# A graph attention layer with residual and layer norm: another way to the last row tile's statistics, earlier range tests, and the last group stored in two parts

## The chip, the cores and the metric

The kernel runs on one core of a Trainium2 chip. The metric is device microseconds of one execution; lower is better. Engines are named as the profile names them: PE (TensorE matmul), PEld (its weight loads), DVE (VectorE), ACT (ScalarE), POOL (GpSimd) and SP (SyncE, which issues loads). A q behind a name (ACTq, POOLq) is that engine's sequencer: semaphore waits, branches and DMA issues.

## The reference

`x` is (8, 2048, 256) float32, `adj` is (8, 2048, 2048) int32 of zeros and ones.

```python
Wh = jnp.einsum('bnd,od->bno', h, W)
s1 = Wh @ a1; s2 = Wh @ a2
e = jax.nn.leaky_relu(s1[:, :, None] + s2[:, None, :], negative_slope=0.2)
e = jnp.where(adj > 0, e, -9e15)
h_prime = jnp.einsum('bij,bjd->bid', jax.nn.softmax(e, axis=-1), Wh)
x = _layernorm(x + h_prime, axis=-1)      # mean and variance over 256 columns, eps 1e-5
```

## The kernel before

The 8 x 2048 rows are 128 row tiles of 128 rows (`STEPS` = 128); four row tiles make a group (`GROUPS` = 32), loaded and stored as one. `run(group)` walks over the groups on every engine; each engine's order is written out by hand and the engines meet only at semaphores.

For step s, PE does 32 matmuls (`aggregate`, lines 478 and 479) over the 16 node tiles of the batch into one of two PSUM banks, and beside that the projections and transposes for later steps. The rest of a row tile is a chain over three engines:

- ACT `upper_half` (line 636) copies the upper half of the bank; DVE `Finish.halves` (line 782) adds the two halves, `divisor` (line 787) takes the reciprocal of the softmax denominator, and `residual` (line 795) writes columns 0 to 254 of `yb` with `sums`, the sum over them. A small DVE_READ_ACCUMULATOR follows it and writes `sums`. Column 255 of a whole group is copied by POOL (line 416).
- POOL forms `tot` (line 418) and the negated mean `nmu` (line 422); ACT `squares` (line 643) makes the sum of squared differences `ssq`, with a read of its accumulator behind it; POOL forms the variance plus epsilon `ve` (line 425), `rs` = `ve` to the power -0.5 (line 429) and `nb` = `nmu` * `rs` (line 432), which raises `rs_ok`.
- ACT `normalise` (line 650) scales the tile in place; after a group's fourth tile it issues the store of all four (line 654, 512 KB) on its own queue.

DVE `check` (lines 806 and 808) tests a group's four variances against two bounds, after `rs_ok` of the group's fourth tile. Behind the last group stand, on DVE, the last row tile's three operations, the last `check`, and the score test: a memset of `ones` (line 925), two comparisons over all of `qc` (lines 926 and 928), a reduction (line 931), a reduction of `ok` (line 932), their product (line 935). PE sums that over the partitions (line 543) and DVE writes `verdict` (line 937). SP, PE, DVE and ACT each load `verdict` and skip `general()`, a slow path that is not taken for these inputs. ACT waits, ahead of its verdict wait (line 711), until all stores have landed. All engines then meet at the end of the program (its instructions carry line 91).

Of the kernel before, what the change touches and what calls it, by code (L numbers as in the profile page):

```python
# [19 lines left out]
P = 128  # L20
ALPHA = 0.2
NEG_INF = -9.0e15
LN_EPS = 1e-5
# [44 lines left out]
def gat_kernel(nc, x, adj, W, a, out):  # L68
# [22 lines left out]
    with ExitStack() as ctx:  # L91
        def sb(name, shape, dt=F32):
            return ctx.enter_context(nc.sbuf_tensor(name, shape, dt))
# [41 lines left out]
        in_range = sb("in_range", [P, 2, STEPS, 2])  # L135
        verdict = sb("verdict", [P, 1], I32)
        ones = sb("ones", [P, P])
        zeros = sb("zeros", [P, R, 1])
        g_st = sb("g_st", [P, 16])
        spare = sb("spare", [P, 5])  # L140
# [42 lines left out]
        last_ok = sem("last_ok")  # L183
        wp_ok = sem("wp_ok")
        mean_ok = sem("mean_ok")
        sq_ok = sem("sq_ok")
        rs_ok = sem("rs_ok")
        o_ok = sem("o_ok")
# [1 line left out]
        ok_all_chain = sem("ok_all_chain")  # L190
        ok_ps = sem("ok_ps")
        verdict_ok = sem("verdict_ok")

        g_x_in = sem("g_x_in")
        g_xT_ps = sem("g_xT_ps")
# [189 lines left out]
        @block.gpsimd  # L385
        def _(pool):
            nc.gpsimd.memset(ident[:], 0.0).then_inc(ident_zero, 1)
            pool.wait_ge(ident_zero, 1)
            nc.gpsimd.affine_select(out=ident[:], in_=ident[:], compare_op=ALU.not_equal, fill=1.0, base=0,
                                    pattern=[[-1, P]], channel_multiplier=1).then_inc(ident_ok, 1)  # L390
            pool.wait_ge(consts_ok, 14)
            K = 3

            def four_words(X):

                wait(pool, ext_ok, X * 4 + 4)
                four = qc[:, bass.ds(X * 4, 4), :]
                nc.gpsimd.tensor_tensor(word_half[:, bass.ds(X * 4, 4), :, HIGH], four,
                                        down[:], ALU.mult).then_inc(hi_chain, 1)
                wait(pool, hi_chain, X + 1)  # L400
                nc.gpsimd.tensor_tensor(word_half[:, bass.ds(X * 4, 4), :, LOW], four,
                                        word_half[:, bass.ds(X * 4, 4), :, HIGH],
                                        ALU.subtract).then_inc(words_ok, 1)

            def group(b, gp, gpar, par):
                for c in range(4):
                    at = At(b, gp, gpar, c, par)
                    if c == 2 and at.proj:
                        four_words(at.G + 4)
                    slot, row, i = row_home(at.s)  # L410
                    s = at.s

                    if c == 0:
                        wait(pool, xr_in[slot], 32 * b + 16 * gp + 16)
                        wait(pool, stored[slot], 32 * b + 16 * gp + 16)
                        nc.gpsimd.tensor_tensor(yb[:, slot, :, D1:D], xr[:, slot, :, D1:D], zeros[:], ALU.add).then_inc(last_ok, 1)
                    wait(pool, y_ok, s + 1 + U0)
                    nc.gpsimd.tensor_tensor(tot[:, i:i + 1], sums[:, slot, row:row + 1], xr[:, slot, row, D1:D],  # L418
                                            ALU.add).then_inc(pool_chain, 1)
                    wait(pool, last_ok, at.G + 1)  # L420
                    wait(pool, pool_chain, s * K + 1)
                    nc.gpsimd.tensor_tensor(nmu[:, slot, row:row + 1], tot[:, i:i + 1], consts[:, 2:3],
                                            ALU.mult).then_inc(mean_ok, 1)
                    wait(pool, sq_ok, s + 1)
                    nc.gpsimd.tensor_scalar(ve[:, slot, row:row + 1], ssq[:, slot, row:row + 1], 1.0 / D, LN_EPS,  # L425
                                            ALU.mult, ALU.add).then_inc(pool_chain, 1)
                    wait(pool, o_ok, s - 1)
                    wait(pool, pool_chain, s * K + 2)
                    nc.gpsimd.tensor_tensor(rs[:, i:i + 1], ve[:, slot, row:row + 1], consts[:, 1:2], ALU.pow).then_inc(pool_chain, 1)  # L429
                    wait(pool, mean_ok, s + 1)  # L430
                    wait(pool, pool_chain, s * K + 3)
                    nc.gpsimd.tensor_tensor(nb[:, i:i + 1], nmu[:, slot, row:row + 1], rs[:, i:i + 1],  # L432
                                            ALU.mult).then_inc(rs_ok, 1)

            for X in range(GN):
                four_words(X)
            run(group)
# [140 lines left out]
        def _(act):  # L578
# [59 lines left out]
            def squares(r):  # L638
# [4 lines left out]
                nc.scalar.activation(sq[:], yb[:, slot, row], ACT.Square, bias=nmu[:, slot, row:row + 1],  # L643
                                     accum_out=ssq[:, slot, row:row + 1]).then_inc(sq_ok, 1)

            def normalise(r):

                slot, row, i = row_home(r)
                act.wait_ge(rs_ok, r + 1)
                nc.scalar.activation(yb[:, slot, row], yb[:, slot, row], ACT.Identity,  # L650
                                     bias=nb[:, i:i + 1], scale=rs[:, i:i + 1]).then_inc(o_ok, 1)
                if row == 3:
                    act.wait_ge(o_ok, r + 1)
                    act.dma_start(outf[bass.ds(r // R * GR, GR), :].rearrange("(c p) d -> p c d", p=P),
                                  yb[:, slot]).then_inc(stored[slot], 16)

            def first_batch():

# [36 lines left out]
            run(group)  # L695
            upper_half(STEPS - 1)
            normalise(STEPS - 2)
            squares(STEPS - 1)
            normalise(STEPS - 1)
            for i in range(2):  # L700
                act.wait_ge(stored[i], GROUPS // 2 * 16 + 16)

            def general():
                with act.Fori(0, B * NT) as k:
# [11 lines left out]
        def _(dve):  # L716
# [83 lines left out]
            def check(r):  # L800

                slot, row, i = row_home(r)
                if row < 3:
                    return
                dve.wait_ge(rs_ok, r + 1)
                nc.vector.scalar_tensor_tensor(out=ok[:, 0], in0=ve[:, slot], scalar=VAR_MIN, in1=ok[:, 0],
                                               op0=ALU.is_gt, op1=ALU.mult)
                nc.vector.scalar_tensor_tensor(out=ok[:, 1], in0=ve[:, slot], scalar=VAR_MAX, in1=ok[:, 1],
                                               op0=ALU.is_lt, op1=ALU.mult)

            def first_mask(slot):

# [71 lines left out]

            first_batch()

            def group(b, gp, gpar, par):
                for c in range(4):
                    at = At(b, gp, gpar, c, par)
                    s, n, m = at.s, at.s + 16, at.s + 4  # L890
                    rows = Finish(at)
                    pair = at.G * 2 + (c + 5) // 2
                    if at.fold:
                        fold(pair, pair % 2)
                    if rows.on:
                        rows.halves()
                    if at.xpose:
                        x_low(n + 1)
                    if rows.on:
                        rows.divisor()  # L900
                    if at.fold:
                        pack(pair, pair % 2)
                    if rows.on:
                        rows.residual()
                    if at.split:
                        unpack(c, at.G * 2 + 2 + c // 2, m)
                    if s > 2:
                        check(s - 3)
                    if at.split:
                        if c == 0:  # L910

                            wait(dve, s1_in[1 - gpar], 32 * b + 16 * gp + 16 * ((gpar + 1) // 2) + 16)
                        weights(c, m, 1 - gpar, (at.G + 1) // GN * GN)
                    if at.proj:
                        value_low(n)
# [3 lines left out]
            rows.halves()  # L919
            rows.divisor()  # L920
            rows.residual()
            check(STEPS - 1)

            flat = [in_range[:, i].rearrange("p s c -> p (s c)") for i in range(2)]
            nc.vector.memset(ones[:], 1.0).then_inc(ok_all_chain, 1)
            nc.vector.tensor_scalar(in_range[:, 0], qc[:], Q_MAX, None, ALU.is_lt).then_inc(ok_all_chain, 1)
            dve.wait_ge(ok_all_chain, 2)
            nc.vector.scalar_tensor_tensor(out=in_range[:, 1], in0=qc[:], scalar=Q_MIN, in1=in_range[:, 0],
                                           op0=ALU.is_gt, op1=ALU.mult).then_inc(ok_all_chain, 1)
            dve.wait_ge(ok_all_chain, 3)  # L930
            nc.vector.tensor_reduce(all_ok[:, 0:1], flat[1], AX_X, ALU.min).then_inc(ok_all_chain, 1)
            nc.vector.tensor_reduce(all_ok[:, 1:2], ok[:].rearrange("p k r -> p (k r)"), AX_X, ALU.min)\
              .then_inc(ok_all_chain, 1)
            dve.wait_ge(ok_all_chain, 5)
# [4 lines left out]
            def general():  # L939
                CH = 11  # L940

                for i in range(2):
                    dve.wait_ge(stored[i], GROUPS // 2 * 16 + 16)

                for i, free in enumerate((g_xT_ps, g_wh_ok, g_mask_ok, g_res_ok)):
                    nc.vector.memset(g_st[:, i:i + 1], 0.0).then_inc(free, 1)
# [83 lines left out]
```

## Time and profile before

| | |
|---|---|
| median of 3 runs | 839.0 us (837.35 to 839.17) |
| profiled execution, its own time | 838.9 us |
| its span in the profile | 837.1 us |
| PE busy | 805.8 us (96%) |
| DVE busy | 757.9 us (91%) |
| ACT busy | 628.2 us (75%) |
| POOL busy | 195.6 us (23%) |
| HBM | 231 GB/s over the span |

The span is the profiled stretch from the first to the last instruction; the execution's own time is 1.8 us longer. Busy shares are averages over the whole span: the last few microseconds, to which most of the edits belong, have to be read from rows of their own.

### The profile page before, as it was taken

To read this page: it belongs to the slowest core of one execution; us is meant where nothing else is said; L and a number is where in the kernel's file an instruction comes from. 1 tells how busy PE (TensorE), PEld (TensorE's weight loads), DVE (VectorE), ACT (ScalarE), POOL (GpSimd) and SP (SyncE) were. 2 spreads that over 40 slices of the span, in tenths; PEclk is the share of its full clock that TensorE was granted. 3 is DMA by queue.
4 is the path that set the end of the run, shared out by engine and by line. 5 is a ranking of instruction groups with operands and counts; after the bars stand their busy time and mean duration, and the time that the engine had idled before them with its cause. 6 is when DMAs were issued, how large, how long until landed. Compare 5 with 4: busy or idle time off the path is not lost.

```text
span 837.1 us, 16211 instructions
## 1 busy us (share of the span) xinstructions
PE 805.8 (96%) x5266; PEld 523.8 (63%) x5266; DVE 757.9 (91%) x1759; ACT 628.2 (75%) x1160; POOL 195.6 (23%) x742
## 2 busy tenths in 40 slices
PE   5579999999999999999999999999999999999996
PEld 4446666666666666666666666666666666666663
DVE  4879999999999999999999999999999999999962
ACT  5677878878778787787887877878778788777622
POOL 0002222122222222222222222222222222222222
PEclk9899999999999999999999999999999999999999
DMA  9699999999898888988888898878888787788300
GB/s 312 208 201 295 244 234 235 269 272 266 236 220 249 235 264 265 259 217 213 260 251 261 266 238 232 238 227 262 264 262 234 211 224 239 239 253 241 124 26 26
DMA packets 139989, 194.06 MB, mean 232 GB/s; under 512 B 20992, under 2 KB 70400, under 8 KB 139904
## 3 DMA queue, kind: packets, MB, share of 16 engines
q1 hardware_dynamic: 106640, 176.18, 73.8%
q10 hardware_dynamic: 33264, 16.84, 7.0%
q8 instruction: 42, 0.69, 0.4%
q14 instruction: 43, 0.35, 0.2%
HBM read 176.16 MB, written 16.84 MB: 231 GB/s over the span
## 4 chain that ended last, share of the span: by engine, by line
PE 92%; DMA 2%; DVE 1%; ACT 1%; issue 0%; POOL 0%; SPq 0%; POOLq 0%; ACTq 0%; DVEq 0%
PE acc L478 52%; PE acc L479 26%; PE ps_w L470 9%; PE ps_x L463 3%; DMA xr<-in_x 2%; PE ps_c L488 2%; DVE w L852 0%; ACT mask L622 0%; DVE ps_e L843 0%; DVE mask L821 0%; DVE yb L795 0%; ACT sq L643 0%; PE ps_w L543 0%; POOL rs L429 0%; SPq L308 0%
## 5 line engine op out<-in xcount | busy, mean ns | idle before, releaser
L478 PE MATMUL acc<-v,w 128*128 128x512 f16 x2048 | 671.9, 379 | 0.5 <-DVE w L852 0.5
L479 PE MATMUL acc<-v,w 128*128 128x256 f16 x2048 | 558.0, 272 | 0.0
L852 DVE SCALAR_TENSOR_TENSOR w<-s1r,words,ps_e 128x512 f32<-128x512 f32 x512 | 348.4, 744 | 5.8 <-issue 0.4
L478 PEld LDWEIGHTS acc<-v,w 128*128 128x128 f16 x2048 | 200.2, 98 | 230.1 <-DVE w L852 0.7
L622 ACT ACTIVATE mask<-adj_q,consts 128x2048 uint8<-128x2048 int32 x126 | 326.5, 2591 | 10.8 <-DMA adj_q<-in_adj 9.5
L479 PEld LDWEIGHTS acc<-v,w 128*128 128x128 f16 x2048 | 200.3, 98 | 23.6
L636 ACT ACTIVATE upper<-acc 128x256 f32<-128x256 f32 x128 | 48.9, 382 | 118.3 <-PE acc L479 118.3
L470 PE MATMUL ps_w<-wt_hl,xT 128*128 128x258 f16 x768 | 110.5, 281 | 4.5 <-DVE v L754 4.4
L425 POOL TENSOR_SCALAR ve<-ssq 128x1 f32<-128x1 f32 x128 | 24.4, 190 | 333.4 <-ACT sq L643 333.4
L843 DVE TENSOR_SCALAR ps_e<-ps_c,bits 128x256 int32<-128x256 int32 x192 | 98.9, 546 | 0.0
L782 DVE TENSOR_TENSOR z<-acc,upper 128x256 f32<-128x256 f32 x128 | 54.3, 424 | 44.2 <-ACT upper L636 41.2
L470 PEld LDWEIGHTS ps_w<-wt_hl,xT 128*128 128x128 f16 x768 | 76.4, 100 | 16.3 <-DVE xT L745 3.9
L643 ACT ACTIVATE sq<-yb,nmu 128x256 f32<-128x256 f32 x128 | 64.5, 504 | 27.7 <-ACT yb L650 16.6
L650 ACT ACTIVATE yb<-yb,nb,rs 128x256 f32<-128x256 f32 x128 | 75.0, 586 | 1.3 <-POOL nb L432 1.3
L429 POOL TENSOR_TENSOR rs<-ve,consts 128x1 f32<-128x1 f32 x128 | 70.2, 549 | 18.9
L795 DVE SCALAR_TENSOR_TENSOR yb<-z,rd,xr 128x255 f32<-128x255 f32 x128 | 61.7, 482 | 4.8 <-DMA xr<-in_x 2.2
L754 DVE SCALAR_TENSOR_TENSOR v<-ps_w,dj,v 128x256 f16<-128x256 f32 x128 | 61.4, 479 | 3.4 <-ACT v L606 3.4
L418 POOL TENSOR_TENSOR tot<-sums,xr 128x1 f32<-128x1 f32 x128 | 24.3, 190 | 157.1 <-DVE yb L795 156.4
L606 ACT ACTIVATE v<-ps_w,dj 128x256 f16<-128x256 f32 x128 | 60.8, 475 | 0.0
L745 DVE SCALAR_TENSOR_TENSOR xT<-ps_x,xT 128x256 f16<-128x256 f32 x128 | 53.7, 420 | 6.4 <-ACT xT L593 5.7
L593 ACT ACTIVATE xT<-ps_x 128x256 f16<-128x256 f32 x128 | 48.6, 380 | 14.1 <-PE ps_w L470 10.9
L463 PE MATMUL ps_x<-ident,xg 128*128 128x128 f32 x248 | 49.0, 281 | 5.4 <-DVE xT L745 3.3
(66 smaller groups left out, 412.9 us busy)
## 6 DMA issues: line engine op xcount, KB each, us to landing
adj_q<-in_adj SPq DMA_DIRECT2D x128, 1024.0 KB, 12.1
xr<-in_x SPq DMA_DIRECT2D x33, 512.0 KB, 14.4
out_y<-yb ACTq DMA_DIRECT2D x32, 512.0 KB, 13.7
xg<-in_x SPq DMA_DIRECT2D x31, 512.0 KB, 10.1
s1r<-s_rows SPq DMA_DIRECT2D x31, 256.0 KB, 9.6
s_rows<-words ACTq DMA_DIRECT2D x31, 2.0 KB, 10.8
w_sb<-in_L_gnn_W SPq DMA_DIRECT2D x1, 256.0 KB, 2.8
a_sb<-in_L_gnn_a SPq DMA_DIRECT2D x1, 2.0 KB, 2.7
```

The costliest lines, as they stand in the source:

```text
L429: nc.gpsimd.tensor_tensor(rs[:, i:i + 1], ve[:, slot, row:row + 1], consts[:, 1:2], ALU.pow).then_inc(pool_chain, 1)
L463: mm = pe.transpose(ps_x[n % 2][:, kb * P:(kb + 1) * P], home[:, n % R, kb * P:(kb + 1) * P], ident[:])
L470: mm = pe.matmul(ps_w[i][:, 0:PM], xT[:, i, xp, kb, :], wt_hl[:, wp, kb, :], start=(kb == 0 and xp + wp == 0), stop=(kb == KB - 1 and wp = ...
L478: pe.matmul(acc[c % 2][:], w_half[:, gpar, t, HIGH, rows], vt, start=(t == 0), stop=False)
L479: mm = pe.matmul(acc[c % 2][:, 0:D], w_half[:, gpar, t, LOW, rows], vt[:, 0:D], start=False, stop=(t == NT - 1))
L622: nc.scalar.activation(bytes_of[:, slot * QC * R:(slot + 1) * QC * R].rearrange("p (j r) -> p r j", r=R), adj_q[:, slot], ACT.Sign, bias=c ...
L643: nc.scalar.activation(sq[:], yb[:, slot, row], ACT.Square, bias=nmu[:, slot, row:row + 1], accum_out=ssq[:, slot, row:row + 1]).then_inc( ...
L650: nc.scalar.activation(yb[:, slot, row], yb[:, slot, row], ACT.Identity, bias=nb[:, i:i + 1], scale=rs[:, i:i + 1]).then_inc(o_ok, 1)
L754: nc.vector.scalar_tensor_tensor(out=vt[:, LO], in0=ps_w[i][:, NX:NX + D], scalar=dj[:, i:i + 1], in1=vt[:, HI], op0=ALU.mult, op1=ALU.sub ...
L795: nc.vector.scalar_tensor_tensor(out=yb[:, self.slot, self.c, 0:D1], in0=z[:, 0:D1], scalar=rd[:, i:i + 1], in1=xr[:, self.slot, self.c, 0 ...
L843: last = nc.vector.tensor_scalar(edge_words[:, i], codeT[:, c // 2], bits[:, k:k + 1], bits[:, 0:1], ALU.logical_shift_right, ALU.bitwise_and)
L852: last = nc.vector.scalar_tensor_tensor(out=w[:, slot, c * TQ + j], in0=s1r[:, slot], scalar=words[:, (first + c) * TQ + j, 1:2], in1=edge ...
```

## The change

For the last row tile alone, POOL's `tot` and `nmu` and ACT's `squares` are replaced by two DVE operations, `bn_stats` over the 256 columns of the tile and `bn_aggr`, which give mean and variance; POOL's new `last_row` makes `ve`, `nmu`, `rs` and `nb` from them. `ve` raises a semaphore of its own, `var_ok`, in every step, and `check` waits for it in place of `rs_ok`; the two instructions of `check` raise `checked`. The score test moves from the end into step `STEPS - 2` of DVE's program. The last group is stored as three row tiles, after the third one's `normalise`, and then one.

```diff
@@ POOL, group()
+                    if s == STEPS - 1:
+                        last_row(slot, row, i)
+                        return
...
-                                            ALU.mult, ALU.add).then_inc(pool_chain, 1)
+                                            ALU.mult, ALU.add).then_inc(var_ok, 1)
                     wait(pool, o_ok, s - 1)
-                    wait(pool, pool_chain, s * K + 2)
+                    wait(pool, var_ok, s + 1)
...
+            def last_row(slot, row, i):
+
+                pool.wait_ge(last_mv, 1)
+                nc.gpsimd.tensor_scalar(ve[:, slot, row:row + 1], mv[:, 1:2], 1.0, LN_EPS,
+                                        ALU.mult, ALU.add).then_inc(var_ok, 1)
+                pool.wait_ge(o_ok, STEPS - 2)
+                nc.gpsimd.tensor_scalar(nmu[:, slot, row:row + 1], mv[:, 0:1], -1.0, 0.0,
+                                        ALU.mult, ALU.add).then_inc(mean_ok, 1)
+                pool.wait_ge(var_ok, STEPS)
+                nc.gpsimd.tensor_tensor(rs[:, i:i + 1], ve[:, slot, row:row + 1], consts[:, 1:2], ALU.pow).then_inc(pool_chain, 1)
+                pool.wait_ge(mean_ok, STEPS)
+                pool.wait_ge(pool_chain, (STEPS - 1) * K + 1)
+                nc.gpsimd.tensor_tensor(nb[:, i:i + 1], nmu[:, slot, row:row + 1], rs[:, i:i + 1],
+                                        ALU.mult).then_inc(rs_ok, 1)
@@ ACT
+            def store_rows(r, lo, hi):
+
+                slot = r // R % 2
+                act.dma_start(outf[bass.ds((r + lo) * P, (hi - lo) * P), :].rearrange("(c p) d -> p c d", p=P),
+                              yb[:, slot, lo:hi]).then_inc(stored[slot], 16)
...
+                    if r == STEPS - 1:
+                        store_rows(r - 3, 3, R)
+                    else:
+                        store_rows(r - 3, 0, R)
...
             normalise(STEPS - 2)
-            squares(STEPS - 1)
+            act.wait_ge(o_ok, STEPS - 1)
+            store_rows(STEPS - R, 0, R - 1)
             normalise(STEPS - 1)
-            for i in range(2):
-                act.wait_ge(stored[i], GROUPS // 2 * 16 + 16)
+            act.wait_ge(stored[0], GROUPS // 2 * 16 + 16)
+            act.wait_ge(stored[1], GROUPS // 2 * 16 + 32)
@@ DVE, check()
-                dve.wait_ge(rs_ok, r + 1)
+                dve.wait_ge(var_ok, r + 1)
...
-                                               op0=ALU.is_gt, op1=ALU.mult)
+                                               op0=ALU.is_gt, op1=ALU.mult).then_inc(checked, 1)
...
-                                               op0=ALU.is_lt, op1=ALU.mult)
+                                               op0=ALU.is_lt, op1=ALU.mult).then_inc(checked, 1)
@@ DVE, group(): the score test, taken out of the end as scores()
+                    if s == STEPS - 2:
+                        scores()
@@ DVE, behind run(group)
             rows.residual()
+            dve.wait_ge(y_ok, STEPS + U0)
+            dve.wait_ge(last_ok, GROUPS)
+            nc.vector.bn_stats(st[:], yb[:, rows.slot, rows.c]).then_inc(last_st, 1)
+            dve.wait_ge(last_st, 1)
+            nc.vector.bn_aggr(mv[:], st[:]).then_inc(last_mv, 1)
             check(STEPS - 1)
...
+            dve.wait_ge(checked, 2 * GROUPS)
```

## Rows read from the trace of the kernel before

**Rows 1.** Windows: us, then busy us of each engine, TensorE clock, DMA share, GB/s.

```profile
100.00:750.00 650.00, 650.00 (x4306) 423.81 (x4304) 616.08 (x1418) 516.43 (x942) 161.22 (x606) 1.00 0.86 246
...
828.20:837.10 8.90, 0.63 (x3) 0.50 (x2) 2.83 (x13) 2.07 (x5) 1.31 (x5) 0.79 0.17 60
```

**Rows 2.** Timeline of the last row tile: start us, us, engine, line, operation, [idle before].

```profile
828.56 0.59 ACT L650 ACTIVATE yb<-yb,nb,rs 128x256 f32<-128x256 f32 x1
...
829.76 0.08 DVE L795 DVE_READ_ACCUMULATOR yb<-z,rd,xr 128x1 f32 x1
829.93 0.19 POOL L418 TENSOR_TENSOR tot<-sums,xr 128x1 f32<-128x1 f32 x1 [2.73 <-DVE yb L795]
830.26 0.19 POOL L422 TENSOR_TENSOR nmu<-tot,consts 128x1 f32<-128x1 f32 x1
830.48 0.51 ACT L643 ACTIVATE sq<-yb,nmu 128x256 f32<-128x256 f32 x1 [1.33 <-POOL nmu L422]
...
831.17 0.19 POOL L425 TENSOR_SCALAR ve<-ssq 128x1 f32<-128x1 f32 x1 [0.72 <-ACT sq L643]
831.51 0.55 POOL L429 TENSOR_TENSOR rs<-ve,consts 128x1 f32<-128x1 f32 x1
832.20 0.19 POOL L432 TENSOR_TENSOR nb<-nmu,rs 128x1 f32<-128x1 f32 x1
...
832.42 0.60 ACT L650 ACTIVATE yb<-yb,nb,rs 128x256 f32<-128x256 f32 x1 [1.34 <-POOL nb L432]
...
833.05 0.38 ACTq L654 DMA_DIRECT2D out_y<-yb  x1
```

**Rows 3.** Issues by line: KB each, median us from issue to landing.

```profile
out_y<-yb ACTq DMA_DIRECT2D x2, 512.0 KB, 2.8
...
a_sb<-in_L_gnn_a SPq DMA_DIRECT2D x1, 2.0 KB, 2.7
```

**Rows 4.** Sequencer instructions behind the verdict, by line: ns, first and last start us.

```profile
L711 ACTq EVENT_SEMAPHORE  x1: 917/917/917, 835.0 to 835.0; - x1
...
L91 DVEq DRAIN  x1: 17/17/17, 836.5 to 836.5; - x1
L91 ACTq DRAIN  x1: 8/8/8, 836.9 to 836.9; - x1
```

**Rows 5.** Timeline of the range tests and the verdict on DVE.

```profile
832.42 0.16 DVE L806 SCALAR_TENSOR_TENSOR ok<-ve,ok 128x4 f32<-128x4 f32 x1 [2.58 <-POOL nb L432]
...
832.50 0.16 DVE L808 SCALAR_TENSOR_TENSOR ok<-ve,ok 128x4 f32<-128x4 f32 x1
832.64 0.17 DVE L925 MEMSET ones<- 128x128 f32 x1
832.72 0.23 DVE L926 TENSOR_SCALAR in_range<-qc 128x256 f32<-128x256 f32 x1
...
833.44 0.42 DVE L931 TENSOR_REDUCE all_ok<-in_range 128x1 f32<-128x256 f32 x1
...
834.80 0.16 DVE L937 TENSOR_SCALAR verdict<-ps_w 128x1 int32<-128x1 f32 x1 [0.68 <-PE ps_w L543]
```

**Rows 6.** Timeline of DVE in two steps before the end.

```profile
813.55 0.16 DVE L787 RECIPROCAL rd<-z 128x1 f32<-128x1 f32 x1
813.85 0.48 DVE L795 SCALAR_TENSOR_TENSOR yb<-z,rd,xr 128x255 f32<-128x255 f32 x1
...
818.30 0.42 DVE L782 TENSOR_TENSOR z<-acc,upper 128x256 f32<-128x256 f32 x1 [3.95 <-ACT upper L636]
```

**Rows 7.** Timeline of POOL: two operations of which neither needs the other.

```profile
811.40 0.19 POOL L432 TENSOR_TENSOR nb<-nmu,rs 128x1 f32<-128x1 f32 x1
811.55 0.20 POOL L416 TENSOR_TENSOR yb<-xr,zeros 128x4 f32<-128x4 f32 x1
```

**Rows 8.** Windows over the last store's packets, columns as in rows 1.

```profile
833.50:834.00 0.50, 0.00 (x0) 0.00 (x0) 0.47 (x3) 0.00 (x0) 0.00 (x0) 0.50 0.03 10
...
834.50:835.00 0.50, 0.26 (x2) 0.18 (x1) 0.16 (x1) 0.00 (x0) 0.00 (x0) 0.50 1.08 385
```

More of the change, by code:

```diff
@@ L137, in gat_kernel @@
         ones = sb("ones", [P, P])
+        st = sb("st", [P, 6])
+        mv = sb("mv", [P, 2])
         zeros = sb("zeros", [P, R, 1])
@@ L185, in gat_kernel @@
         mean_ok = sem("mean_ok")
+        var_ok = sem("var_ok")
+        last_st = sem("last_st")
+        last_mv = sem("last_mv")
         sq_ok = sem("sq_ok")
@@ L192, in gat_kernel @@
         verdict_ok = sem("verdict_ok")
+        checked = sem("checked")
         g_x_in = sem("g_x_in")
@@ L391, in _ @@
             pool.wait_ge(consts_ok, 14)
-            K = 3
+            K = 2
             def four_words(X):
@@ L425, in group @@
                     nc.gpsimd.tensor_scalar(ve[:, slot, row:row + 1], ssq[:, slot, row:row + 1], 1.0 / D, LN_EPS,
-                                            ALU.mult, ALU.add).then_inc(pool_chain, 1)
+                                            ALU.mult, ALU.add).then_inc(var_ok, 1)
                     wait(pool, o_ok, s - 1)
-                    wait(pool, pool_chain, s * K + 2)
+                    wait(pool, var_ok, s + 1)
                     nc.gpsimd.tensor_tensor(rs[:, i:i + 1], ve[:, slot, row:row + 1], consts[:, 1:2], ALU.pow).then_inc(pool_chain, 1)
                     wait(pool, mean_ok, s + 1)
-                    wait(pool, pool_chain, s * K + 3)
+                    wait(pool, pool_chain, s * K + 2)
                     nc.gpsimd.tensor_tensor(nb[:, i:i + 1], nmu[:, slot, row:row + 1], rs[:, i:i + 1],
                                             ALU.mult).then_inc(rs_ok, 1)
+            def last_row(slot, row, i):
[11 more added lines that the diff above has]
+                                        ALU.mult).then_inc(rs_ok, 1)
             for X in range(GN):
@@ L653, in normalise @@
                     act.wait_ge(o_ok, r + 1)
-                    act.dma_start(outf[bass.ds(r // R * GR, GR), :].rearrange("(c p) d -> p c d", p=P),
-                                  yb[:, slot]).then_inc(stored[slot], 16)
+                    if r == STEPS - 1:
+                        store_rows(r - 3, 3, R)
+                    else:
+                        store_rows(r - 3, 0, R)
             def first_batch():
@@ L885, in _, with scores @@
             first_batch()
+            def scores():
+                flat = [in_range[:, i].rearrange("p s c -> p (s c)") for i in range(2)]
+                nc.vector.memset(ones[:], 1.0).then_inc(ok_all_chain, 1)
+                nc.vector.tensor_scalar(in_range[:, 0], qc[:], Q_MAX, None, ALU.is_lt).then_inc(ok_all_chain, 1)
+                dve.wait_ge(ok_all_chain, 2)
+                nc.vector.scalar_tensor_tensor(out=in_range[:, 1], in0=qc[:], scalar=Q_MIN, in1=in_range[:, 0],
+                                               op0=ALU.is_gt, op1=ALU.mult).then_inc(ok_all_chain, 1)
+                dve.wait_ge(ok_all_chain, 3)
+                nc.vector.tensor_reduce(all_ok[:, 0:1], flat[1], AX_X, ALU.min).then_inc(ok_all_chain, 1)
             def group(b, gp, gpar, par):
@@ L921, in _ @@
             rows.residual()
-            check(STEPS - 1)
[L924 to L931, printed above, removed]
+            dve.wait_ge(y_ok, STEPS + U0)
[3 more added lines that the diff above has]
+            nc.vector.bn_aggr(mv[:], st[:]).then_inc(last_mv, 1)
+            check(STEPS - 1)
+            dve.wait_ge(checked, 2 * GROUPS)
             nc.vector.tensor_reduce(all_ok[:, 1:2], ok[:].rearrange("p k r -> p (k r)"), AX_X, ALU.min)\
@@ L942, in general @@
                 for i in range(2):
-                    dve.wait_ge(stored[i], GROUPS // 2 * 16 + 16)
+                    dve.wait_ge(stored[i], GROUPS // 2 * 16 + 16 + 16 * i)
                 for i, free in enumerate((g_xT_ps, g_wh_ok, g_mask_ok, g_res_ok)):
```

## The prediction, made before the changed kernel was run

> **What bounds the kernel now.** I read the windows first. From 100 to 750 us PE is busy 650.00 of 650.00 us, DVE 616.08 and ACT 516.43 [rows 1]: the middle is PE's, and an edit there counts only if it makes PE wait. From 828.2 to 837.1 us PE has 0.63 us of work: 8.9 us in which one row tile is finished, stored, and the program ends [rows 1]. Nearly all of the change lies there.
>
> The timeline of that stretch is one thread. The last accumulator read of DVE ends at 829.84 (829.76 + 0.08). Then come POOL's `tot` 829.93 and `nmu` 830.26, ACT's squares 830.48, POOL's `ve` 831.17, `rs` 831.51 and `nb` 832.20, ACT's scaling 832.42, the store's issue 833.05 [rows 2]. So 3.21 us from DVE's last write to the issue, of which 1.67 (829.84 to 831.51) get from the finished row to the start of `rs`. Operations of 0.19 us follow one another at 0.33 or 0.34: the hand-overs cost nearly as much as the work.
>
> Then two ends run side by side, the store and the verdict. The store lands 2.8 us after its issue, at 835.85 [rows 3]. The verdict is written by 834.96 (834.80 + 0.16) [rows 5]. Which one ends the program is read from the sequencers: ACT's wait begins to show at 835.0, when the verdict is there, and holds 0.917 us more, until 835.91, and ACT's drain at 836.9 is the last; DVE, which had only the verdict to wait for, drains at 836.5 [rows 4]. The chain of waits in the profile follows the verdict, but the store is about 0.4 us later than it. From landing to the span's end (837.1) are 1.25 us of loading the verdict, branching and meeting; I keep that as a constant, and the 1.8 us between span and execution time too.
>
> **The statistics.** Out go `tot`, `nmu`'s wait for it, squares and the read of their accumulator. In come, on DVE behind the residual:
> - The wait for `y_ok` and `last_ok`. Neither is late, but there are two. With several waits ahead, the residual started 0.14 us after the reciprocal it needs (813.71 to 813.85 [rows 6]); with one, the range tests start 0.03 after the `nb` they wait for (832.39 to 832.42 [rows 2, 5]). I take 0.08, ends 0.03 and 0.14.
> - `bn_stats`, not in this trace. The nearest rows read the same 128x256 float32: a reduction at 0.42, a comparison with one source at 0.23 [rows 5]. A statistic that had to pass twice would be 0.84. I take 0.42, as it is a reduction; ends 0.23 and 0.84.
> - 0.03 for the wait between the two, and `bn_aggr` on six numbers: nearest are the tiny tests at 0.16 [rows 5]; upper end the 0.42 of a whole row's reduction. I take 0.16.
> - 0.08 or 0.09 to POOL, as from the accumulator read to `tot` [rows 2].
> - On POOL `ve`, then `nmu`, then `rs`. `ve` to `rs` is 0.34 today, of which 0.15 is a wait [rows 2]. `nmu` needs nothing of `ve`, and POOL starts an unrelated operation 0.15 after the one before [rows 7], so it fits into that wait: 0.34 stays. Were nothing of it hidden, it would add the 0.33 of `tot` to `nmu` [rows 2].
>
> Finished row to `rs`: 0.08 + 0.42 + 0.03 + 0.16 + 0.08 + 0.34 = 1.11 against 1.67, so 0.56 us sooner. Cheap ends (0.03, 0.23) make it 0.80; with the dear ones (0.14, 0.84, 0.42) it is 0.74 worse, that is -0.18. From `rs` on nothing changes (0.69 to `nb`, 0.22 to ACT, 0.63 to the issue): the issue comes at 832.49. Squares vanish from ACT, which then idles; nobody gains by that.
>
> **The store.** ACT issues three tiles after the scaling of row tile 126, which ends at 829.15 (828.56 + 0.59 [rows 2]). The issue holds ACT's queue 0.38 us, until about 829.6; the next thing queued is the last scaling, at 831.86, so this is covered by 2.2 us of idling (uncovered it would cost 0.38). Landing within 2.8 us, at 832.0, the three tiles are gone before the last tile's issue. That last issue carries 128 KB in place of 512. Of the 2.8 us today, the first packets show just before 834.0, about 0.93 after issue (share 0.03 in the half microsecond up to 834.0), and they move at 385 GB/s [rows 8]: 524,288 bytes in 1.36 us, which leaves 1.44 fixed. A quarter of the bytes takes 0.34; 1.02 us saved, 1.78 from issue to landing. Ends: nothing saved, because a load of 2 KB took 2.7 us at the start of the program [rows 3] (with others in flight around it), and about 0.3 more saved, if a third of the 0.93 before the first packet goes with the number of packets.
>
> The Trainium skill speaks against a cut like this one: its page "DMA: Bandwidth & Descriptors", section "Anatomy of one DMA", gives each transfer about 2.0 us fixed plus bytes over 436 GB/s, by which the last store would be 2.3 us, an estimate from that page; it was measured on another issue path, and the row of today's 512 KB store is below its 3.2. By its own difference the cut would save 0.9 us, by its 2.3 against the row's 2.8 only 0.5.
>
> **The verdict.** `check` goes from `rs_ok` to `var_ok`, and the score test, 832.64 to 833.86 or 1.2 us [rows 5], goes from the end into step 126, in front of the add at 818.30 that had been waiting 3.95 us [rows 6]; it is hidden there with 2.7 to spare, and uncovered it would cost its 1.2. Its wide operations could disturb POOL's `tot` beside them, but that row tile is scaled only when the next upper half has been copied, a step later. At the end `ve` is ready at 830.80, the tests start about 830.84, and the verdict, 2.54 us behind them now, is 1.3 to 1.5 behind them then: 832.3, against 834.96. The 2.7 us so won are worth nothing by themselves: the store still lands later (834.27) and ACT's wait sets the end.
>
> **The middle.** `var_ok` replaces a count on another semaphore one for one. `checked` adds two increments to each of 32 groups. I cost them at nothing, covered by DVE's 34 us of slack in 650 [rows 1]; what they cost without it is the last rival below.
>
> **Sum.** 0.56 + 1.02 = 1.58 us off the end: landing 834.27, span 835.5, execution 838.9 - 1.6 = 837.3 us. The median of the runs shown, 839.0, is the profiled execution's time within 0.1, so the same 837.3 stands against it. What a measurement of this kernel can tell from no change is 0.2%, 1.7 us: the forecast lies just about on that bound, and on which side of it a measurement falls hangs on a tenth of a microsecond.
>
> **Rivals.**
> - Cheaper than reckoned (18%): `bn_stats` runs like the comparison at 0.23 or the first packet comes sooner for a small store. 0.2 to 0.6 us more: 836.7 to 837.1. For it: 0.93 us before a packet moves is long. Against: a statistic over a row is a reduction.
> - The small store lands hardly sooner (11%): only the 0.56 is won, 838.3. For it the 2.7 us of 2 KB; against it that the packets of the large store visibly take 1.4 of its 2.8. The estimate from the Trainium skill's page "DMA: Bandwidth & Descriptors" above, 2.3 us for the last store, would put the time at 837.8, between this case and the forecast.
> - Dear statistics (12%): two passes and a slow `bn_aggr`. The way over DVE is then as long as the old one or 0.2 longer, and only the store's 1.02 is left: 837.9 to 838.1. For it: POOL and ACT needed two passes too. Against: one instruction over a row.
> - DVE delays PE in the middle (5%), the case that ends slower. Place: `check`, 32 times. Today its second test starts 0.08 after the first though that takes 0.16 [rows 5]: they overlap. If an increment ended that, 32 x 2 x 0.08 = 5.1 us of DVE time. It decides once more than 1.6 of these 5.1 reach PE; all of them give 838.9 - 1.6 + 5.1 = 842.4. Against it: PE shows no idle time in 650 us beside a DVE with 34 [rows 1].
> - That the change does nothing, because something else sets the end, I give no share of its own: verdict and store both come sooner, and nothing else ends within 2 us of them.
>
> **How the numbers follow.** The forecast itself has the remaining 54%, with 837.0 to 837.6 as its own range. Faster by over 0.2% is below about 837.2: the cheap case's 18% and 22 of the forecast's 54, 40%. Within 0.2%: the other 32, the small store's 11 and the dear statistics' 12, less one, 54%. Slower: the middle's 5% and one for the unknown, 6%. The range runs from the cheap case with some of the runs' own spread (they differ by 1.8 us) to the store that saves nothing: 836.4 to 838.5.
>
> **What would show it.** In the new profile: `bn_stats` near 0.42 and `bn_aggr` near 0.16; `rs` about 1.1 us after the last accumulator read; two small issues on ACT's queue, at 829.2 and 832.5, the second landing 1.8 us later; the verdict near 832.3; ACT's drain still the last of all, with its wait for the store longer than now; score test at 814.4 to 815.6 and the adds at 818.3 and after not moved. I am wrong if the last store needs 2.3 us or more, if `rs` does not come sooner, if DVE's or PE's drain is the last, or if PE shows idle time before 828 us.

## The result and the profile after

The changed kernel has a median of 835.5 us (834.76 to 839.52, 22 runs), the kernel before, over as many runs beside it, 837.2 us (836.07 to 839.84). The ratio is 0.9978, with a 95% interval from 0.9968 to 0.9987: 1.8 us faster, between 1.1 and 2.7. The forecast gain was 1.6 us, which lies inside; the forecast time, 837.3 us with a range from 836.4, does not hold the 835.5.

The timeline of the last row tile, changed kernel (it answers to [rows 2] and [rows 5]):

```profile
827.34 0.38 ACT L660 ACTIVATE upper<-acc 128x256 f32<-128x256 f32 x1 [2.40 <-PE acc L503]
...
828.24 0.38 ACTq L673 DMA_DIRECT2D out_y<-yb  x1
...
828.82 0.08 DVE L828 DVE_READ_ACCUMULATOR yb<-z,rd,xr 128x1 f32 x1
828.94 0.43 DVE L970 BATCH_NORM_STATS2 st<-yb 128x6 f32<-128x256 f32 x1
829.40 0.18 DVE L972 BATCH_NORM_AGGREGATE mv<-st 128x2 f32<-128x6 f32 x1
829.67 0.19 POOL L447 TENSOR_SCALAR ve<-mv 128x1 f32<-128x1 f32 x1 [3.43 <-DVE mv L972]
...
829.94 0.19 POOL L450 TENSOR_SCALAR nmu<-mv 128x1 f32<-128x1 f32 x1
...
830.09 0.55 POOL L453 TENSOR_TENSOR rs<-ve,consts 128x1 f32<-128x1 f32 x1
...
830.78 0.19 POOL L456 TENSOR_TENSOR nb<-nmu,rs 128x1 f32<-128x1 f32 x1
831.00 0.60 ACT L680 ACTIVATE yb<-yb,nb,rs 128x256 f32<-128x256 f32 x1 [2.80 <-POOL nb L456]
831.00 0.16 DVE L981 TENSOR_SCALAR verdict<-ps_w 128x1 int32<-128x1 f32 x1 [0.48 <-PE ps_w L567]
831.63 0.35 ACTq L673 DMA_DIRECT2D out_y<-yb  x1
```

From the end of the accumulator read (828.90) `rs` follows after 1.19 us, before after 1.67; the issue follows after 2.73, before after 3.21. So 0.48 us are won by the statistics.

The two parts of the last group's store in the changed kernel, KB each and us to landing (before: 512 KB in 2.8 [rows 3]):

```profile
out_y<-yb ACTq DMA_DIRECT2D x1, 384.0 KB, 2.8
out_y<-yb ACTq DMA_DIRECT2D x1, 128.0 KB, 1.7
```

The last tile lands 1.7 us after its issue, at 833.35: 1.1 us won. The sequencers of the changed kernel ([rows 4] before):

```profile
L744 ACTq EVENT_SEMAPHORE  x1: 1347/1347/1347, 832.0 to 832.0; - x1
...
L91 DVEq DRAIN  x1: 17/17/17, 832.3 to 832.3; - x1
...
L91 ACTq DRAIN  x1: 8/8/8, 834.4 to 834.4; - x1
```

ACT's wait ends at 833.35, with the landing, and ACT's drain is the last by 2.1 us where it was by 0.4. The store still sets the end.

The score test sits where the prediction put it, changed kernel, timeline of DVE:

```profile
813.38 0.17 DVE L923 MEMSET ones<- 128x128 f32 x1
...
814.18 0.42 DVE L929 TENSOR_REDUCE all_ok<-in_range 128x1 f32<-128x256 f32 x1
817.35 0.42 DVE L815 TENSOR_TENSOR z<-acc,upper 128x256 f32<-128x256 f32 x1 [2.75 <-ACT upper L660]
```

The add behind it still waits 2.75 us for ACT, where it waited 3.95 [rows 6]: the test fell into idle time. The middle of the changed kernel, same columns as [rows 1]:

```profile
100.00:750.00 650.00, 650.00 (x4304) 423.59 (x4303) 615.40 (x1418) 516.58 (x941) 160.20 (x604) 1.00 0.84 246
```

PE is busy all the time, as before. Yet the span is 2.5 us shorter (834.6 against 837.1) while the end became only 1.6 us shorter. To split a span, I read from here on the start of ACT's copy of the upper half for the seventh and for the last row tile; what follows the last copy I call the tail, 837.1 - 828.28 = 8.8 us before and 834.6 - 827.34 = 7.3 us after.

### The profile page after: what moved, and what is told of

It is laid out like the page before. It is cut to its first block, busy times and chain, and to the rows that moved or that the text cites. A ratio compares the mean times of both kernels' runs of the same rounds, so it can differ in the third digit from the quotient of the medians.

```text
span 834.6 us, 16209 instructions
## 1 busy us (share of the span) xinstructions
PE 806.4 (97%) x5266; PEld 524.2 (63%) x5266; DVE 758.5 (91%) x1761; ACT 627.9 (75%) x1158; POOL 195.6 (23%) x741
## 4 chain that ended last, share of the span: by engine, by line
PE 93%; DVE 1%; ACT 0%; issue 0%; POOL 0%; POOLq 0%
PE acc L502 53%; PE acc L503 27%; PE ps_w L494 9%; PE ps_x L487 3%; PE ps_c L512 2%; DVE w L885 0%; ACT yb L680 0%; POOL rs L453 0%; DVE ps_e L876 0%; DVE st L970 0%; DVE z L815 0%; ACT upper L660 0%; POOLq L91 0%; DVE mv L972 0%; POOL ve L447 0%
## 5 line engine op out<-in xcount | busy, mean ns | idle before, releaser
L625 ACT ACTIVATE dj<-ps_w,consts 128x1 f32<-128x1 f32 x128 | 33.4, 261 | 27.6 <-PE ps_w L494 27.6
```

## The experiments

Ratios in this table can be compared only where the runs of the kernel before beside them are the same. Those had a median of 837.2 us (22 runs) beside the changed kernel, 837.1 us (31 runs) beside store alone to tests alone, 839.15 us (23 runs, up to 843.98) beside two and two to last row on DVE, and 837.25 us (29 runs) beside the last four. The column of copies gives the start of the seventh and of the last copy in the one profiled execution.

| kernel | seventh copy | last copy | span | tail | ratio to before, interval |
|---|---|---|---|---|---|
| before | 94.32 | 828.28 | 837.1 | 8.8 | |
| changed | 93.38 | 827.34 | 834.6 | 7.3 | 0.9978 (0.9968 to 0.9987) |
| store alone | 94.67 | 828.62 | 837.1 | 8.5 | 0.9992 (0.9981 to 1.0004) |
| store whole | 93.61 | 827.57 | 835.9 | 8.3 | 0.9986 (0.9976 to 0.9997) |
| tests late | 92.55 | 826.50 | 834.1 | 7.6 | 0.9987 (0.9977 to 0.9996) |
| tests alone | 91.65 | 825.61 | 835.3 | 9.7 | 1.0008 (0.9997 to 1.0020) |
| two and two | 95.28 | 829.24 | 836.9 | 7.7 | one run |
| branch first | 93.22 | 827.18 | 833.7 | 6.5 | 0.9980 (0.9958 to 1.0002) |
| last row on DVE | 92.60 | 826.56 | 832.4 | 5.8 | 0.9978 (0.9958 to 0.9998) |
| before, again | 93.12 | 827.08 | 835.9 | 8.8 | 0.9993 (0.9981 to 1.0005) |
| changed, again | 92.68 | 826.64 | 833.9 | 7.3 | 0.9980 (0.9969 to 0.9992) |
| tests alone, again | 94.85 | 828.80 | 838.0 | 9.2 | 1.0001 (0.9990 to 1.0011) |
| last row on DVE, again | 91.77 | 825.72 | 831.6 | 5.9 | 0.9956 (0.9942 to 0.9970) |

**Store alone.**

```diff
 (kernel before)
             normalise(STEPS - 2)
+            act.wait_ge(o_ok, STEPS - 1)
+            store_rows(STEPS - R, 0, R - 1)
             squares(STEPS - 1)
             normalise(STEPS - 1)      # stores its own tile only
...
```

> The kernel before with the last group's store in three tiles and one, and nothing else of the change. The tail is what I read: from the start of the last upper-half copy on ACT to the end of the span, 8.8 us in the kernel before, 7.2 to 7.3 in the changed one. Theory (two ends, the later one counts): the small store lands 1.7 us after its issue, about 1.1 us sooner, but then the verdict is the later end and DVE's drain the last, so the tail is 8.4 to 8.5: only 0.4 of the 1.1 is won. Rival (the parts add up): tail 7.7. On which side part of the gain came from ahead of the tail, the start of the last upper-half copy tells nothing by itself, as it should scatter by about 1 us from execution to execution.

The tail is 8.5 us, as the theory has it. Sequencers of this kernel:

```profile
L721 ACTq EVENT_SEMAPHORE  x1: 38/38/38, 835.3 to 835.3; - x1
...
L91 ACTq DRAIN  x1: 8/8/8, 836.4 to 836.4; - x1
...
L91 DVEq DRAIN  x1: 17/17/17, 836.8 to 836.8; - x1
```

ACT's wait is over as soon as the verdict is there (0.04 us in place of 0.92): the small store, 1.7 us from its issue at 833.40, is no longer what it waits for. Now DVE drains last. Of 1.1 us won on the store, 0.3 to 0.4 reach the end; the interval of the ratio takes in no change. DVE's drain is here 0.3 us behind PE's (836.5), and 0.4 us of its way is a gap behind its load of the verdict that the tests-late kernel below doesn't have.

**Store whole.**

```diff
 (changed kernel)
             normalise(STEPS - 2)
-            act.wait_ge(o_ok, STEPS - 1)
-            store_rows(STEPS - R, 0, R - 1)
             normalise(STEPS - 1)      # stores all four tiles
...
```

> The changed kernel with the last group stored as one 512 KB store; statistics and tests as changed. Theory: the issue comes as early as in the changed kernel (2.7 us after DVE's last accumulator read), landing takes 2.8 us instead of 1.7, ACT's drain is the last: tail 8.3 to 8.4, about 1.1 longer than the changed kernel and 0.5 shorter than before. Rival (store size hardly matters, fixed time dominates): tail 7.3 to 7.6.

The tail is 8.3, 1.0 to 1.1 longer than the changed kernel's: the theory's figure. The one store of the last group in this kernel, and the last two of the two-and-two kernel below:

```profile
out_y<-yb ACTq DMA_DIRECT2D x1, 512.0 KB, 2.8
```

```profile
out_y<-yb ACTq DMA_DIRECT2D x2, 256.0 KB, 2.1
```

**Two and two.**

```diff
 (changed kernel)
-                        store_rows(r - 3, 3, R)
+                        store_rows(r - 3, 2, R)
...
+            act.wait_ge(o_ok, STEPS - 2)
+            store_rows(STEPS - R, 0, 2)
             upper_half(STEPS - 1)
             normalise(STEPS - 2)
-            act.wait_ge(o_ok, STEPS - 1)
-            store_rows(STEPS - R, 0, R - 1)
```

> The changed kernel with the last group stored as two tiles and two (256 KB last instead of 128 KB). Theory (a fixed part of about 1.4 us and 385 GB/s): issue to landing 2.0 to 2.1 us instead of 1.7, tail 7.5 to 7.7. Rival (a floor, no size effect below 512 KB): 1.7, tail 7.2 to 7.3. Rival (the last tile's time is mostly the number of stores): 2.8 as for the larger ones.

2.1 us to landing, tail 7.7, in one execution. So 128, 256 and 512 KB land after 1.7, 2.1 and 2.8 us: about 0.36 us for each 128 KB over a fixed 1.35, an estimate from these three. Both rivals are out. The 384 KB store is not always on that line, which gives it 2.4: it took 2.5 in store alone and in both profiles of last row on DVE, but 2.8 in both profiles of the changed kernel, in tests late and in branch first (more under tests alone). The Trainium skill's page "DMA: Bandwidth & Descriptors", section "Anatomy of one DMA", has the same shape for transfers that GpSimd issues, a fixed part and bytes over a rate, with about 2.0 us fixed. The stores here are ACT's, and their measured 1.7 for 128 KB is already below that; the measurement decides.

**Tests late.**

```diff
 (changed kernel)
-                    if s == STEPS - 2:
-                        scores()
...
-                dve.wait_ge(var_ok, r + 1)
+                dve.wait_ge(rs_ok, r + 1)
...
             check(STEPS - 1)
+            scores()
```

> The changed kernel with the tests put back: the variance test waits for rs_ok again and the score test stands at the end. My prediction called the earlier tests worth nothing by themselves. Theory (two ends, the later one counts): put back, the verdict comes 2.5 us after nb, DVE's drain is then later than ACT's by 0.6 to 0.7, and the tail is 7.9 to 8.1 instead of 7.2: worth 0.7 as a condition of the rest. Rival (they are worth nothing here either, the store still decides): tail 7.2 to 7.3.

The tail is 7.6: the direction of the theory, half its size. Sequencers of this kernel, with DVE's load of the verdict:

```profile
L1050 DVEq TENSOR_LOAD <-verdict x1: 546/546/546, 832.7 to 832.7; - x1
L1050 DVEq FUSED_REGOPS  x1: 213/213/213, 833.3 to 833.3; - x1
...
L91 ACTq DRAIN  x1: 8/8/8, 833.8 to 833.8; - x1
L91 DVEq DRAIN  x1: 17/17/17, 833.9 to 833.9; - x1
```

The verdict is the later end here, and ACT and DVE leave together. I had DVE's way from the verdict to its drain at 1.5 us, as in the kernel before. There its load and the register operation after it stood apart:

```profile
L1007 DVEq TENSOR_LOAD <-verdict x1: 542/542/542, 835.0 to 835.0; - x1
L1007 DVEq FUSED_REGOPS  x1: 213/213/213, 835.9 to 835.9; - x1
```

Between the end of the load and the next start lie about 0.4 us before and hardly 0.1 here. That 0.35 us is most of the miss: 7.9 to 8.1 were expected, 7.6 came.

**Tests alone, twice.**

```diff
 (kernel before)
+                    if s == STEPS - 2:
+                        scores()               # no longer behind the last group
...
-                dve.wait_ge(rs_ok, r + 1)
+                dve.wait_ge(var_ok, r + 1)      # both tests raise checked; ve raises var_ok
...
```

> The kernel before with only the tests moved (variance test on var_ok with its two counted instructions, score test two steps sooner). Theory: tail 8.8 as before, since the store is the later end, and no idle time of TensorE and no longer step anywhere in the middle (6.2 us per row tile up to step 110). Rival (the counted tests cost VectorE 0.08 us each and it delays TensorE): up to 5 us longer. Rival (the earlier verdict is what gained): tail 8.3 or less.

> The kernel with only the tests moved, unchanged. In its first profile the last 512 KB store took 3.7 us to land where the kernel before took 2.8, with a trickle of packets at the end, and the tail was 9.7 instead of the 8.8 expected. Theory (a single late transfer): 2.8 us and a tail of 8.8, ratio to the kernel before 0.9995 to 1.0005. Rival (engines that finish early and load the verdict during the transfer hold it up): 3.5 us or more again, tail 9.5 or more, ratio 1.001.

PE has no idle time and the middle is as long as everywhere (below), so the counted tests cost nothing there: the slow rival of the prediction is out. But the tail is 9.7 and 9.2 us, not 8.8, and by as much as the last store is late. That store, in the first and in the second profile,

```profile
out_y<-yb ACTq DMA_DIRECT2D x1, 512.0 KB, 3.7
```

```profile
out_y<-yb ACTq DMA_DIRECT2D x1, 512.0 KB, 3.2
```

lands 0.9 and 0.4 later than the 2.8 of the kernel before. The first misses its expectation, the second both of its own. The times can't tell a loss of that size from none: 1.0008 and 1.0001, with intervals up to 1.0020 and 1.0011. That other engines load the verdict during the transfer doesn't explain it by itself: in the store-whole kernel the verdict is also long there when the packets move, and it took 2.8.

The traces show something else beside it. Each of them has one packet of instructions on queue 14 near the end of the program, of 0.01 MB. In the first profile of tests alone, window 832.1 to 832.3 us, it stands among the packets of the last store (queue 10); in the kernel before, window 835.5 to 837.1, it comes when the store's packets are over:

```profile
q10 hardware_dynamic: 73, 0.07, 105.8%
q14 instruction: 1, 0.01, 9.7%
```

```profile
q14 instruction: 1, 0.01, 1.7%
```

Behind it a trickle of store packets goes on until 833.6 in the first profile; in the second it starts with the store's last packet (836.1). In the other three profiles with a 512 KB store at the end it lies 1.1 us or more away from the store's packets, and all three landed in 2.8. The 384 KB stores sort the same way: 2.8 us in the four profiles in which that packet starts with the store's last one, 2.5 in the three in which it comes later. That fits all of them, but no run moved this packet, so the cause is not shown. What stands is that the tests alone won nothing in either profile.

**Branch first.**

```diff
 (changed kernel, ACT)
-            act.wait_ge(stored[0], GROUPS // 2 * 16 + 16)
-            act.wait_ge(stored[1], GROUPS // 2 * 16 + 32)
             ...
             with act.If(act.value_load(verdict[0:1, 0:1], min_val=0, max_val=1) != 0):
                 general()
+            act.wait_ge(stored[0], GROUPS // 2 * 16 + 16)
+            act.wait_ge(stored[1], GROUPS // 2 * 16 + 32)
```

> The changed kernel with one thing more: ACT loads the verdict and takes its branch first, and waits for the stores behind it. Theory: in the changed kernel about 1.2 us stand between the store's landing and the end, about 1.0 of it ACT's load of the verdict, its register work and its branch; put ahead of the landing they are free: tail 6.2 to 6.4, 0.9 to 1.0 shorter than the changed kernel. Rival (the end of the program costs the same from whichever comes last): tail 7.2 to 7.3.

Tail 6.5 against 7.3: 0.7 to 0.8 won, less than the 0.9 to 1.0 expected. ACT's sequencer in this kernel:

```profile
L743 ACTq TENSOR_LOAD <-verdict x1: 483/483/483, 831.9 to 831.9; - x1
...
L746 ACTq EVENT_SEMAPHORE  x1: 17/17/17, 833.2 to 833.2; - x1
...
L91 ACTq DRAIN  x1: 8/8/8, 833.4 to 833.4; - x1
```

The verdict is loaded during the transfer, and between landing and drain are 0.2 us where there were 1.0. The ratio's interval, on an occasion where the kernel before scattered by 7 us, shows no gain for certain, only that it is hardly slower.

**Last row on DVE.**

```diff
 (branch-first kernel)
             nc.vector.bn_aggr(mv[:], st[:]).then_inc(last_mv, 1)
+            dve.wait_ge(last_mv, 1)
+            nc.vector.tensor_scalar(ve[:, rows.slot, 3:4], mv[:, 1:2], 1.0, LN_EPS, ALU.mult, ALU.add).then_inc(last_ve, 1)
...
+            dve.wait_ge(rs_ok, STEPS)        # POOL makes rs alone, after last_ve
+            nc.vector.tensor_scalar(yb[:, rows.slot, 3], yb[:, rows.slot, 3], mv[:, 0:1], rs[:, 1:2],
+                                    ALU.subtract, ALU.mult).then_inc(last_o, 1)
...
-            normalise(STEPS - 1)
+            act.wait_ge(last_o, 1)
+            store_rows(STEPS - R, R - 1, R)
```

> As the branch-first kernel, and the last row tile goes on with VectorE: it forms ve itself, POOL only rs, and VectorE scales the tile (nmu, nb and ACT's scaling fall away for that tile). Theory (the hand-overs are the cost): the issue comes 1.9 us after DVE's last accumulator read instead of 2.7, tail 5.4 to 5.7, and DVE's drain is about as late as ACT's. Rival (VectorE's tests now queue ahead of its scaling and eat the gain): issue 2.4 us or more behind, tail 6.0 or more. In time against the kernel before, 3.0 to 3.4 us faster, ratio 0.996 to 0.9965.

> The kernel that goes on with VectorE in the last row tile and branches before it waits for the stores, unchanged, for its time beside the changed kernel on one chip. Theory (tails add nothing elsewhere): tail 5.8 to 5.9 against 7.2 of the changed kernel and 8.8 of the kernel before, so 3.0 us or 0.9965 of the kernel before, 1.4 us ahead of the changed one. Rival (its DVE scaling at 0.41 us and its two close ends make the tail vary): tail above 6.2.

The timeline of the second profile:

```profile
827.20 0.08 DVE L819 DVE_READ_ACCUMULATOR yb<-z,rd,xr 128x1 f32 x1
...
828.00 0.15 DVE L965 TENSOR_SCALAR ve<-mv 128x1 f32<-128x1 f32 x1
...
828.30 0.55 POOL L450 TENSOR_TENSOR rs<-ve,consts 128x1 f32<-128x1 f32 x1 [3.66 <-DVE ve L965]
...
828.97 0.41 DVE L975 TENSOR_SCALAR yb<-yb,mv,rs 128x256 f32<-128x256 f32 x1
```

The last store's issue in this profile is the last of these:

```profile
L666 ACTq DMA_DIRECT2D out_y<-yb x33: 352/444/447, 84.0 to 829.4; - x33
```

`rs` starts 1.02 us after the read, the scaled row is there at 829.38, and the issue comes 2.1 us after the read, where it came after 2.7 in the changed kernel and 1.9 were expected. The tail is 5.8 and 5.9: less won than the first expectation had it (5.4 to 5.7), and as the second had it. The scaling took 0.41 us, where a comparison on as many elements took 0.23 [rows 5]. In time the two occasions differ. On the first the ratio was 0.9978 (0.9958 to 0.9998), outside the expected 0.996 to 0.9965, and the median 837.24 us was no better than branch first's 836.96. On the second it was 0.9956 (0.9942 to 0.9970) against 0.9980 for the changed kernel, 833.75 us (5 runs) against 835.72 (11). The tails account for 1.4 of these 2.0 us. The rest can be the start: four of the five runs had a mean granted TensorE clock of 0.993, four of the eleven one of 0.992, and these four against four are 1.0 us apart.

**Before and changed, again.** No edit.

> The kernel before once more, unchanged, as a control. My forecast of 837.3 us started from an execution of 838.9 us and three runs around 839.0; over more runs the kernel before has a median near 837. Theory (the miss is the starting point, and it scatters ahead of the seventh row tile): from the seventh upper-half copy to the last one 733.96 us, as in every profile so far, tail 8.8, and the time of the seventh copy anywhere from 91.5 to 95.5 us (94.3 in the first profile). Rival (the kernel before is really slower ahead of the tail than the changed one): seventh copy at 94 or more again.

> The changed kernel once more, unchanged. Theory (only the tail differs): 733.96 us between the seventh and the last upper-half copy, tail 7.2 to 7.3, seventh copy scattered as that of the kernel before (93.4 in the first profile), ratio to the kernel before 0.9975 to 0.9988. Rival (the changed kernel also starts sooner): seventh copy at 93.4 or less, ratio 0.997 or less.

The seventh and the last copy of the upper half, timeline of ACT: kernel before, first profile,

```profile
94.32 0.38 ACT L636 ACTIVATE upper<-acc 128x256 f32<-128x256 f32 x1 [0.75 <-PE acc L479]
...
828.28 0.38 ACT L636 ACTIVATE upper<-acc 128x256 f32<-128x256 f32 x1 [2.40 <-PE acc L479]
```

the same kernel, second profile,

```profile
93.12 0.38 ACT L636 ACTIVATE upper<-acc 128x256 f32<-128x256 f32 x1 [1.02 <-PE acc L479]
...
827.08 0.38 ACT L636 ACTIVATE upper<-acc 128x256 f32<-128x256 f32 x1 [2.40 <-PE acc L479]
```

the changed kernel, second profile (the first has 93.38 and 827.34),

```profile
92.68 0.38 ACT L660 ACTIVATE upper<-acc 128x256 f32<-128x256 f32 x1 [1.01 <-PE acc L503]
...
826.64 0.38 ACT L660 ACTIVATE upper<-acc 128x256 f32<-128x256 f32 x1 [2.39 <-PE acc L503]
```

Between the two copies are 733.96 us each time, and within 0.01 the same in all thirteen profiles of the table. The tail repeats to a tenth of a microsecond, too, the two of tests alone apart. What scatters is the stretch before the seventh copy, 91.65 to 95.28 us, over kernels whose code there is the same but for the semaphore that `ve` raises; by 1.2 us between two executions of the kernel before, and by 3.2 between two of tests alone. The rival, that the changed kernel starts sooner by itself, is not needed: its two seventh copies lie inside that scatter. Its condition came half true (a copy at 93.4 or less, but a ratio of 0.9980 and not 0.997), and a shift of a few tenths can't be excluded from so few profiles.

The two executions of tests alone show what goes with the scatter. For each, the window from 20 to 60 us with the columns of [rows 1], and ACT's wait for the adjacency up to 95 us (us in total, times, longest). First profile, seventh copy at 91.65:

```profile
20.00:60.00 40.00, 27.05 (x163) 18.34 (x164) 33.72 (x69) 30.06 (x58) 1.83 (x9) 0.87 0.82 229
...
ACT mask L624 <- DMA adj_q<-in_adj: 0.9, 1, 0.9
```

Second profile, seventh copy at 94.85:

```profile
20.00:60.00 40.00, 26.89 (x147) 18.11 (x145) 31.40 (x60) 28.70 (x60) 1.24 (x6) 0.74 0.76 199
...
ACT mask L624 <- DMA adj_q<-in_adj: 2.4, 3, 1.4
```

Two things differ: the mean granted TensorE clock of that stretch, 0.87 against 0.74 (it alternates between 1.00, the 2.4 GHz level, and 0.50, the 1.2 GHz level, while PE is busy for 27 of the 40 us), and the wait for loads. Neither sorts all profiles by itself. At 0.87 the five seventh copies come at 91.65, 91.77, 92.60, 93.12 and 94.32 us with waits of 0.9, 5.0, 4.8, 6.7 and 9.5 us; at 0.74 they come at 94.67 to 95.28 with waits of only 2.4 to 4.7.

## Why the prediction was wrong

The measured time lies 0.9 us under the range. The step that failed is the last line of the sum: the execution of 838.9 us, with the three runs around 839.0, as the starting point for the result. The kernel before has a median of 837.2 over 22 runs; its first profile had a late seventh row tile (94.3 us, where 93.1 came on repeating), and two of the three runs shown were of that length. The third, 837.35, stood in the table: less the forecast 1.6 it gives 835.75, so a range that took in the runs' own spread had to reach there, and with the cheap case's 0.2 to 0.6 more to about 835.2. I let "some of" that spread in and closed the range at 836.4.

The difference was forecast right: 1.6 us, against 1.8 (1.1 to 2.7) and, on repeating, 0.9980 (0.9969 to 0.9992), or 1.7; the tails differ by 8.8 - 7.3, some 1.6 by the parts below. That it came out to the tenth is luck in part: the statistics won 0.08 less than forecast and the store 0.08 more. It lies on the bound of 0.2% as foreseen: the intervals reach to both sides of it. I gave the faster side 40%.

Step by step:
- Statistics: 0.48 in place of 0.56. `bn_stats` took 0.43 (0.42 forecast), `bn_aggr` 0.18 (0.16). The wait of two semaphores cost 0.04, the cheap end. `nmu` did not fit into the wait between `ve` and `rs`: it started 0.27 after `ve`, and `rs` came 0.42 after `ve` in place of 0.34. That 0.08 is the miss; the other terms cancel.
- Store: 1.1 in place of 1.02. 1.7 us to landing (1.78 forecast), shown to be a matter of size by two and two and store whole.
- From landing to the end 1.2 to 1.25 us, as taken. That this was a constant was too modest: 0.7 to 0.8 of it can be moved ahead of the landing (branch first).
- Tests: at nothing by themselves, which their own kernel bears out as far as no gain goes. But the prediction treated them as a gift that is not needed. Store alone shows that without them (and without the new statistics, which bring the verdict sooner, too) only 0.3 to 0.4 of the store's 1.1 arrives, and tests late that the changed kernel would lose 0.3: they keep the second end out of the way. The 0.4 us between the two ends [rows 4] was the row to draw that from.
- The middle: no cost of the counted tests, as forecast.

## What to carry to other kernels

When two chains run side by side to the end of a program, write down both ends and their distance: an edit on the later one is worth at most that distance until the other is moved too, and edits on the earlier one look worthless until then. A few microseconds at the end can be forecast to one or two tenths where the rows that they come from repeat (here the statistics, the small store, the tail of the last version); where a wait or a transfer did not repeat, the tail missed by 0.3 to 0.9. The starting point of the whole cannot be forecast so, if the start of the program scatters by three; so give the difference, and let the range of the time be as wide as the runs of the kernel before. A profile's stretches between two landmarks (here two copies of the same engine) separate what an edit did from what an execution happened to do.

## What the runs showed of the hardware that I had not expected

- 733.96 us between the seventh and the last copy in thirteen executions, to 0.01 us, at a PE that is busy throughout: with PE as the bound, nothing of the scatter comes from there. In these profiles all but some tenths of it lies in the first 95 us. ACT's waits for adjacency loads there suggest themselves as the reason: 9.5 us in the first profile of the kernel before, 6.7 in its second. But the changed kernel's first profile waits 2.5 us and is later at the seventh copy (93.38) than that second one (93.12), with a mean granted clock of 0.83 against 0.87 from 20 to 60 us. Whole times go with the clock, too: of the 29 runs of the kernel before beside the last four kernels, the seven with a mean granted clock of 0.984 took 839.0 to 839.5 us, the eight with 0.991 took 836.1 to 837.4. That clock and waits together are the cause is argued, not shown; no run varied either.
- After the load of the verdict, DVE's next register operation came about 0.4 us later in all five profiles of the kernel before and of the two kernels built from it, and hardly 0.1 later in all eight of the changed kernel and those built from it, with the same source lines. No run was made for the cause.
- The same 512 KB store, the only transfer of the kernel still in flight, landed after 2.8 us in both profiles of the kernel before and in store whole, and after 3.7 and 3.2 in tests alone, where a packet of instructions came among its packets or with its last.
- A scaling of 128x256 float32 with two per-partition operands took 0.41 us on DVE; the comparison with a constant on as many elements took 0.23 [rows 5]. No run changed the operands alone.
